# A graph network on one core: an attention layer's finish moved into the last steps of its attention, and one-hots made two steps earlier

**Profile.** The page is one execution under the profiler, slowest core; times in us unless marked ns, Lnnn a source line. Parts: engine busy times, 40 slices in busy tenths (PEclk is TensorE's granted clock), DMA queues, the critical chain, the costliest instruction groups (busy, mean ns, idle before and its releaser), DMA issues.

```text
span 5095.4 us, 62340 instructions
## 1 busy us (share of the span) xinstructions
PE 2919.7 (57%) x15472; PEld 2110.1 (41%) x15472; DVE 3072.5 (60%) x9028; ACT 1027.0 (20%) x2805; POOL 3244.5 (64%) x3289
## 2 busy tenths in 40 slices
PE   3120388767888777778777787777910006971100
PEld 2020276646766555556555565555710003431000
DVE  6754256657666778887788877888634332124433
ACT  1000100001000333335333343333510003420000
POOL 4767677776777377772777737776057773027776
PEclk6565699988999889999999999999965557985555
DMA  5656566665666433332333323333156662236665
GB/s 182 196 169 221 183 200 210 206 192 178 212 208 212 140 98 106 106 106 76 100 104 106 106 75 98 105 106 91 57 195 206 206 206 95 99 137 206 206 206 188
DMA packets 279687, 776.82 MB, mean 152 GB/s; under 512 B 64561, under 2 KB 103474, under 8 KB 275506
## 3 DMA queue, kind: packets, MB, share of 16 engines
q0 software_dynamic: 157104, 429.21, 30.1%
q1 hardware_dynamic: 122242, 343.62, 17.6%
HBM read 455.64 MB, written 316.93 MB: 152 GB/s over the span
## 4 chain that ended last, share of the span: by engine, by line
PE 29%; POOL 11%; DVE 10%; issue 7%; DMA 5%; ACT 1%; DVEq 1%; POOLq 0%; ACTq 0%; SPq 0%
POOL HC L497 10%; PE PS L1270 9%; PE PS L1262 7%; DVE W L1887 4%; PE PS L1196 3%; PE PS L959 3%; DMA HC<-table_typ,run_typ 3%; PE PS L1251 3%; DMA HC<-table_rel,run_rel 2%; DVE HC L1951 2%; DVE work L1895 1%; DVE score L1895 1%; PE PS L953 1%; PE PS L1158 1%; PE PS L1339 1%
## 5 line engine op out<-in xcount | busy, mean ns | idle before, releaser
L1708 DVE SCALAR_TENSOR_TENSOR HC<-HC,run_rst 128x256 f32<-128x256 f32 x1890 | 915.3, 484 | 1155.1 <-DMA HC<-table,run_max 496.2
L497 POOL DMA_INDIRECT HC<-table,run_max x1113 | 1144.1, 1028 | 442.4 <-issue 310.4
L473 POOL DMA_INDIRECT HC<-table,idx_src x648 | 636.6, 982 | 428.1 <-DMA table<-B 206.2
L1066 PE MATMUL PS<-AM,ring 128*128 128x256 f32 x3000 | 707.5, 391 | 147.2 <-DVE ring L1691 146.7
L473 POOL DMA_INDIRECT X<-table,idx_src x600 | 578.3, 964 | 183.5 <-issue 133.1
L1066 PEld LDWEIGHTS PS<-AM,ring 128*128 128x128 f32 x3000 | 568.1, 194 | 282.4 <-DVE ring L1691 206.7
L1951 DVE SCALAR_TENSOR_TENSOR HC<-HC,fcol,PS 128x257 f32 x1248 | 592.7, 475 | 152.7 <-PE PS L1270 134.6
L497 POOL DMA_INDIRECT HC<-table_typ,run_typ x391 | 378.8, 969 | 400.7 <-DMA table_typ<-HC 281.9
L1262 PE MATMUL PS<-AM,work 128*128 x3744 | 632.7, 281 | 0.0
L1100 PE MATMUL PS<-ident,HC 128*128 128x128 f32 x10 | 3.4, 445 | 1000.1 <-DVE HC L1708 1000.1
L497 POOL DMA_INDIRECT HC<-table_rel,run_rel x391 | 379.0, 969 | 298.8 <-DMA table_rel<-AM 179.8
(11 more groups left out here) (259 smaller groups left out, 4451.6 us busy)
## 6 DMA issues: line engine op xcount, KB each, us to landing
prefix<-HC SPq DMA_DIRECT2D x485, 512.0 KB, 3.2
table_typ<-HC SPq DMA_DIRECT2D x19, 1024.0 KB, 3.8
HC<-table,run_max POOLq DMA_INDIRECT x1113, 3.2
HC<-table,idx_src POOLq DMA_INDIRECT x648, 2.8
table<-AM SPq DMA_DIRECT2D x15, 640.0 KB, 3.5
table<-B SPq DMA_DIRECT2D x15, 640.0 KB, 3.3
X<-table,idx_src POOLq DMA_INDIRECT x600, 2.8
table_rel<-AM SPq DMA_DIRECT2D x10, 640.0 KB, 4.4
```

Of the source, the lines that this page charges most:

```text
L473: pool.indirect_dma_start(held(t)[:, 0:D], None, table, bass.IndirectOffsetOnAxis(ap=idx_src[:, t:t + 1], axis=0)).then_inc(landed[t % AHE ...
L497: pool.indirect_dma_start(run_slot(k), None, src, bass.IndirectOffsetOnAxis(ap=run_idx[s[1]][:, j:j + 1], axis=0)).then_inc(landed[k], 16)
L1066: last = nc.tensor.matmul(PS[:, (2, 5)[c % 2], 0:D], quads[:, (QUADS * x + g) % 4, b % 4, :], A[:, b, :], start=(b == 0), stop=(b == BLOCK ...
L1708: V.scalar_tensor_tensor(run_slot(k), run_slot((j - 1) % SLOTS), run_rst[:, j:j + 1], fresh, fade, join).then_inc(pooled, 1)
```

**Starting point.**

- median of 3 executions: 5100.06 us (5085.27 to 5100.75)
- profiled execution, time and span: 5097.23 us, 5095.4 us
- busy: TensorE matmuls, VectorE, ScalarE, GpSimd: 57%, 60%, 20%, 64% of the span
- GpSimd, gathers of the attention stages (L473): 1214.9 us in 1,248 gathers
- TensorE, products of the steps (L1270): 797.7 us in 1,248 steps, two passes each
- VectorE, update of the sums (L1951): 592.7 us in 1,248 steps, 475 ns each
- TensorE, turning one-hots (L1251): 127.4 us busy, 382.3 us idle before it

**Task.**

```python
h = relu(x @ w_in + b_in)
for l in range(3):
    q, k, v = h @ wq[l], h @ wk[l], h @ wv[l]
    scores = sum(q[dst] * k[src], axis=1) / sqrt(d)
    exp = exp(clip(scores - segment_max(scores, dst)[dst], -50, 50))
    alpha = exp / (segment_sum(exp, dst)[dst] + 1e-9)
    agg = segment_sum(v[src] * alpha[:, None], dst)
    h = relu(agg @ wp[l] + bp[l] + h)          # the layer's finish
x = x + h
S = relu(layernorm(x))[src]                     # the relational network
for r in range(2):
    msg_r = relu(relu(S @ W_rel[r].T + b_rel[r]) @ W_rel[r].T + b_rel[r])
```

**Patch.** The stage `finish` is gone. Its work per block is done in iterations 424 to 451 of the attention stage's loop, in which the last products (iterations 416 to 447) are still going on: VectorE inverts a block's sum and scales the product by it as it adds h (before, ScalarE scaled the sums ahead of the turn), and it does that ahead of the iteration's `take`; ScalarE, no longer VectorE, copies the turned sums out; TensorE turns and multiplies in the same iterations. The relational part of the third layer becomes a stage of its own, `relate`, behind the whole attention stage, and its reload of X waits for the last product. One-hots of group m + 2 are made in iteration 4m + 1 in place of 4m + 3.

```diff
+WHOLE = TILES + LAG + 1
...
 # SyncE
-                elif s[0] == "finish":
-                    begin(sp, n)
                     if s[1] < LAYERS - 1:
                         write_table(n, B)
                     else:
+                        sp.wait_ge(attended, LAYERS * STEPS)
                         for k in range(PARTS):
                             sp.dma_start(X[:, TRS * k:TRS * (k + 1), :], stash[:, TRS * k:TRS * (k + 1), :]).then_inc(x_in[k], 16)
...
 # ScalarE
+                    def take_sums(b):
+                        act.wait_ge(turned, tu + b + 1)
+                        if b >= 3:
+                            act.wait_ge(mm_done, mm + b - 2)
+                        nc.scalar.activation(agg_cols[:, b % 3, :], PS[:, b % 2, 0:D], ACT.Copy).then_inc(spread, 1)
+                    def clip(b):
+                        act.wait_ge(mm_out, oo + b + 1)
+                        nc.scalar.activation(B[:, b, :], B[:, b, :], ACT.Relu).then_inc(rows_made, 1)
...
-                    for t in range(STEPS + LAG):
+                    for t in range(WHOLE + BLOCKS + 4):
...
                         if WEIGH <= t < STEPS + WEIGH:
                             weigh(t - WEIGH)
+                        if 0 <= t - WHOLE - 1 < BLOCKS:
+                            take_sums(t - WHOLE - 1)
+                        if 0 <= t - WHOLE - 4 < BLOCKS:
+                            clip(t - WHOLE - 4)
...
 # TensorE
+                    def turn_sums(b):
+                        pe.wait_ge(attend_added, t0 + (TILES + b if b < BLOCKS - 1 else STEPS))
+                        if b == 0:
+                            pe.wait_ge(scored, t0 + STEPS)
+                        if b >= 2:
+                            pe.wait_ge(spread, tu + b - 1)
+                        turn(b % 2, A2[:, b, :]).then_inc(turned, 1)
+                    def project_sums(b):
+                        pe.wait_ge(spread, tu + b + 1)
+                        if b >= 2:
+                            pe.wait_ge(mm_out, oo + b - 1)
+                        else:
+                            pe.wait_ge(hot_in, q0 + STEPS // 4)
+                        dense((2, 6)[b % 2], [agg_cols[:, b % 3, c * P:(c + 1) * P] for c in range(K2)],
+                              [wview["Wvp"][:, c, :] for c in range(K2)]).then_inc(mm_done, 1)
...
-                        if t >= LAG:
+                        if LAG <= t < STEPS + LAG:
                             attend(t - LAG)
+                        if 0 <= t - WHOLE < BLOCKS:
+                            turn_sums(t - WHOLE)
+                        if 0 <= t - WHOLE - 2 < BLOCKS:
+                            project_sums(t - WHOLE - 2)
...
 # VectorE
+                    def invert_sum(b):
+                        dve.wait_ge(vec, sums_in[b])
+                        inverted[b] = mark(V.reciprocal(rcol[:, b:b + 1], rcol[:, b:b + 1]))
+                    def sum_of(b):
+                        dve.wait_ge(attend_added, t0 + (TILES + b if b < BLOCKS - 1 else STEPS))
+                        sums_in[b] = mark(V.tensor_scalar(rcol[:, b:b + 1], A2[:, b, D:ROW], SM_EPS, None, ALU.add))
+                    def add_sums(b):
+                        dve.wait_ge(vec, inverted[b])
+                        dve.wait_ge(mm_done, mm + b + 1)
+                        V.scalar_tensor_tensor(B[:, b, :], PS[:, (2, 6)[b % 2], 0:D], rcol[:, b:b + 1], B[:, b, :],
+                                               ALU.mult, ALU.add).then_inc(mm_out, 1)
...
-                        if t % 4 == 3 and (t + 5) // 4 < STEPS // 4:
-                            make_hots((t + 5) // 4)
-                        if t >= LAG:
+                        if t % 4 == 1 and (t + 7) // 4 < STEPS // 4:
+                            make_hots((t + 7) // 4)
+                        if 0 <= t - WHOLE - 3 < BLOCKS:
+                            add_sums(t - WHOLE - 3)
+                        if LAG <= t < STEPS + LAG:
...
                             take(t - LAG, blocks[t % CHUNK])
-                    dve.wait_ge(attend_added, t0 + STEPS)
-                    link(V.tensor_scalar(rcol[:], A2[:, :, D:ROW].rearrange("p b o -> p (b o)"), SM_EPS, None, ALU.add))
-                    V.reciprocal(rcol[:], rcol[:]).then_inc(stage_done, 1)
-                elif s[0] == "finish":
+                        if 0 <= t - WHOLE - 1 < BLOCKS:
+                            invert_sum(t - WHOLE - 1)
+                        if 0 <= t - WHOLE < BLOCKS:
+                            sum_of(t - WHOLE)
+                elif s[0] == "relate":
...
```

More of the change, by code:

```diff
@@ L77, in plan @@
     for layer in range(LAYERS):
-        s += [("project", layer), ("attention", layer), ("finish", layer)]
-    s += [("runs", "rel"), ("runs", "typ")]
+        s += [("project", layer), ("attention", layer)]
+    s += [("relate",), ("runs", "rel"), ("runs", "typ")]
     return s
@@ L86, in made @@
             "project": {"turned": 1, "mm": 1, "out": 1},
-            "finish": {"turned": 1, "mm": 1, "out": 1, "rows": 1}}
+            "attention": {"turned": 1, "mm": 1, "out": 1, "rows": 1},
+            "relate": {"turned2": 1, "centred": 1, "bn": 1}}
     each = dict(each.get(s[0], {}))
-    if s[0] == "finish" and s[1] == LAYERS - 1:
-        each.update(turned2=1, centred=1, bn=1)
     if s[0] == "runs":
@@ L152, in gnn_kernel @@
         hots = W[:, 2048:2048 + HOTS * P // 2].bitcast(BF16).rearrange("p (k e) -> p k e", e=P)
+        agg_cols = work[:, 0:3 * D].rearrange("p (k d) -> p k d", d=D)
         hotT = work[:, 0:OHS * P // 2].bitcast(BF16).rearrange("p (k e) -> p k e", e=P)
@@ L309, in gnn_kernel @@
         tabled = sem("tabled")
-        scaled = sem("scaled")
         first_done = sem("first_done")
@@ L387, in tables @@
         def tables(n):
-            return sum(1 for s in PLAN[:n] if s[0] == "embed" or s[:2] == ("runs", "max") or s[0] == "finish" and s[1] < LAYERS - 1)
+            return sum(1 for s in PLAN[:n] if s[0] == "embed" or s[:2] == ("runs", "max") or s[0] == "attention" and s[1] < LAYERS - 1)
         def columns(s, k, upto=TILES):
@@ L416, in loads @@
         def loads(s):
-            return {"embed": 1, "project": 2, "finish": 5}[s[0]] + (s[1] if s[0] == "project" else 0) if s[0] != "runs" else \
+            return {"embed": 1, "project": 2, "relate": 5}[s[0]] + (s[1] if s[0] == "project" else 0) if s[0] != "runs" else \
                 (1 if s[1] == "max" else 8)
@@ L633, in _ @@
                     else:
+                        sp.wait_ge(attended, LAYERS * STEPS)
                         for k in range(PARTS):
                             sp.dma_start(X[:, TRS * k:TRS * (k + 1), :], stash[:, TRS * k:TRS * (k + 1), :]).then_inc(x_in[k], 16)
[L636 to L641, removed]
+                elif s[0] == "relate":
+                    begin(sp, n)
+                    for i in range(PARTS):
+                        sp.wait_ge(rel_made, TRS * (i + 1))
+                        for r in range(REL2):
+                            to = table_rel[r * NODES:(r + 1) * NODES, :].rearrange("(b p) d -> p b d", p=P)
+                            sp.dma_start(to[:, TRS * i:TRS * (i + 1), :], rel_rows[:, i % 2, :, r, :]).then_inc(rel_tabled[i % 2], 16)
         @block.scalar
@@ L772, in weigh @@
                                              scale=wcol[:, u // CHUNK % 2, u % CHUNK:u % CHUNK + 1]).then_inc(weighted_made, 1)
+                    tu, mm, oo = past(n, "turned"), past(n, "mm"), past(n, "out")
+                    def take_sums(b):
[6 more added lines that the diff above has]
+                        nc.scalar.activation(B[:, b, :], B[:, b, :], ACT.Relu).then_inc(rows_made, 1)
                     take_hots(0)
-                    for t in range(STEPS + LAG):
+                    for t in range(WHOLE + BLOCKS + 4):
                         if t % 4 == 1 and t // 4 + 1 < STEPS // 4:
@@ L781, in _ @@
                             weigh(t - WEIGH)
-                elif s[0] == "finish":
-                    begin(act, n)
[L786 to L798, removed]
+                        if 0 <= t - WHOLE - 1 < BLOCKS:
+                            take_sums(t - WHOLE - 1)
+                        if 0 <= t - WHOLE - 4 < BLOCKS:
+                            clip(t - WHOLE - 4)
+                    act.wait_ge(rows_made, r0 + BLOCKS)
+                    act.sem_inc(stage_done, 1)
+                elif s[0] == "relate":
+                    begin(act, n)
                     def take_nodes(b):
@@ L821, in clip_rel @@
                         nc.scalar.activation(rows, rows, ACT.Relu).then_inc(rel_made, 1)
[L823 to L847, removed]
+                    for i in range(BLOCKS + 8):
+                        if i < BLOCKS:
+                            root(n, i)
+                        if 0 <= i - 3 < BLOCKS:
+                            take_nodes(i - 3)
+                        if 0 <= i - 5 < BLOCKS:
+                            hide(i - 5)
+                        if 0 <= i - 8 < BLOCKS:
```

(60 more changed lines are left out.)

**Effect.** New time over old: 0.9896, so faster.

The changed kernel takes 5041.64 us (median of 4 executions, 5037.77 to 5049.07) against 5096.48 us before (4 executions): a ratio of 0.9896, 95% interval 0.9881 to 0.9912, about 55 us less. Its profiled execution has a span of 5047.3 us, 48.1 less than the one before.

What follows compares the result with a forecast made beforehand. The prediction took the gathers to become the attention loop's limit once the one-hot stall went. It summed 63 us from three layers and 12 us from two overlapped finishes to 75 us, so about 5025 us, range 4975 to 5066.

Steps and rivals of the forecast that it cites:

- TensorE's stall for one-hots goes, and the gathers become the limit: Attention loop: one-hots made two steps earlier remove TensorE's stall (94.5 us in 400); gathers then set the limit.
- Gathers then run at 1.25 to 1.28 us, so 21 us a layer and 63 us in all: Attention stage: layer 1's last score comes at 2917 instead of near 2938; 21 us a layer, 63 in all.
- Finish and remaining steps overlap in 52 us instead of 58, 6 us in each of two layers: Last score to last table write: 25 steps of 1.7 us, 7 ahead, 3 behind; 52 us, before 58.3.
- The third layer gains nothing from the merge: Third layer's end: the relation's pipeline fills again, behind reloads of X that wait for the last step; nothing counted.
- The way to a slower kernel: Gathers hold 1.30 us, merged steps take over 2.5 us, relation stage loses its overlap: about 5140 us; slower 0.05.

**Why the prediction was right in its direction, and where it failed.**

The forecast was 5025 us, the measurement 5042, about 55 us less than before. The main cause is that TensorE no longer stalls for one-hots, so that the loop keeps up with the gathers: the last score of an attention layer begins 3 to 4 us after the layer's last gather, where it began 17 us after it. That is 40 us in three layers, of which longer gathers took 8 back. With the one-hots made two iterations earlier as the only change the kernel went to 0.9935 of its time (33 us); with the finish alone merged into the last iterations to 0.9952 (23 us); with both to 0.9896 (55 us).

1. *TensorE's stall for one-hots goes, and the gathers become the limit.* Right. TensorE's wait fell from 94.5 to 15.6 us in 400, and VectorE began to wait for rows to land. The lag from the start of a layer's last gather to its last score was forecast at 4 us and came out at 3 to 4.

2. *Gathers then run at 1.25 to 1.28 us, so 21 us a layer and 63 us in all.* This is the step that failed. The forecast took 0.949 us, the median of a gather, as what an undisturbed stream needs on average, and so let the stream from first to last gather shrink by 13 us a layer, to about 525 us. It did not shrink: in the three layers it changed by +2.2, +5.7 and 0.0 us, 1.30 to 1.31 us a gather. Gathers lost their last waits for TensorE (the pauses between them are all at 0.305 us, what they were where nothing was waited for), but their own mean rose from 0.973 to 1.001 us.

   That half of the 63 us came all the same is in part luck. The forecast placed the last score of layer 1 before the change near 2938 us, by a table write at 2996.2; the view that it read ended at 3000, the layer's last table write began at 3001.4, and the last score at 2943.1. So the lag before was 17 us and not 12, and its fall gave 13 to 14 us a layer where 8 were counted. From first gather to last score a layer became 10.5, 8.0 and 13.9 us shorter: 32 us.

   What keeps the gathers long is VectorE's one-hot, an operation with two inputs in SBUF: a gather that starts within 0.3 us of the one-hot's start takes 1.19 to 1.47 us instead of 0.95. In 400 us of layer 1, 30 of 78 one-hots began so after the change, 10 of 78 before. That the one-hots do it is shown by exchange: with four one-input operations in place of one two-input operation the gathers took 0.949 us in the mean, also where a one-hot began just ahead of them, and the kernel took 4982 us, about 54 us less than with the change as it is (by the ratios to the kernel before), although VectorE worked 235 us more. With four two-input operations gathers took 1.010 us and the kernel 5057 us. So the forecast stream of about 525 us a layer was reachable (522 to 523 us), but not with this form of one-hot. The kind of the operation changed along with the number of inputs; but with one-input one-hots in place a scan with two inputs in SBUF still lengthened the gathers that it began just ahead of (0.97 to 1.10 us, 12 of 12), and a scan with one of its inputs in PSUM did not (0.94 to 0.95 us, 6 of 6). Why more of the one-hots fall ahead of a gather after the change was read from the timelines, not tested: a score that waits for a landing ties what follows it to the rhythm of the gathers.

   The Trainium skill, "SBUF — State Buffer", section "Who interferes with whom", says that a VectorE instruction with two SBUF inputs contends with a GpSimd instruction that reads SBUF, and one with at most one SBUF input outside certain modes does not. The trace agrees: 1.010 us with two inputs, 0.949 with one. What inside the gather is held up, no run here shows.

3. *Finish and remaining steps overlap in 52 us instead of 58, 6 us in each of two layers.* Right in its mechanism and too small: 47 us, 11 less in each. TensorE is the limit, busy 41.2 of 43 us, but a merged iteration takes 1.52 us and not the 1.7 that was estimated as a sum of 1.1 and 0.6: 24 iterations took 36.5 us, with 10 us ahead of them and 1 behind. In the timeline a step's product begins before the block's product ahead of it has ended, so their times do not simply add.

4. *The third layer gains nothing from the merge.* Nearly right: from its last score to the end of the relation stage it takes 160.8 us instead of 158.3. That the relation's pipeline fills again is the reason that was given for it; no run tests it.

5. *The way to a slower kernel: gathers hold their 1.30 us and merged iterations take over 2.5 us.* Its first half came true. Its second did not (1.52 us), and the first alone only took away half of what the earlier one-hots were to give. The place of VectorE's scale-and-add ahead of the update of the sums plays no part: with it moved behind the update the kernel takes 5038 us.

The sum of the profiled executions closes: 32.4 us (first gather to last score, three layers) + 22.6 (last score to last table write, two layers) - 2.5 (last score to the end of the relation stage, third layer) + 1.9 (everything after) - 6.2 (the attention began later in this execution, in parts the change does not touch) = 48.2 us, and the spans differ by 48.1.

**What to carry to other kernels.**

When a stall goes and another engine becomes the limit, take that engine's pace from its mean, and look at what makes its long instances long, before counting on its median: they may come from the very work that is being moved. Where a VectorE operation with two SBUF tensor inputs runs beside a stream of GpSimd's indirect gathers, and the gathers are the limit, a form with one input is worth a try, even a slower one: here it gave another 54 us. Merging a short stage into the last iterations of the one before is worth at most the difference between the sum of their times and the busy time of the engine that both need; here 11 us of 58, with TensorE busy 41 of the 47 that are left. And before a row is taken for the last of its kind, look whether the view's window ends just behind it.

**What the runs showed of the hardware that was not expected.**

A gather's duration depends on where in it a two-input VectorE operation begins: in this kernel a start in the 0.3 us ahead of the gather cost 0.2 to 0.5 us, one 0.3 to 0.4 us ahead 0.18 us in the mean, and one from 0.6 us into the gather on, next to nothing. Gathers are as long with the short form of the same operation (128 elements, 0.277 us; gathers at 1.010 us in the mean). With the one-input form no gather took more than 1.13 us, and the mean was 0.949 us. A scan with two inputs in SBUF, 0.41 us long, costs a gather up to 0.15 us when it begins just ahead of it.
